# Output stores issued by ACT, and the narrow chunks of a graph kernel laid out without gaps

## The diff under test

The output stores move from SP's instruction stream to ACT's. ACT issues the store of turn b - 1 after its work at pos 8 of turn b, ahead of load_rows, which moves from pos 7 to pos 8. The chunks in raw, a_hi, a_lo and acc are addressed as one contiguous run of tiles x columns elements in each partition, where before each tile of a chunk began at a multiple of 512 columns; this changes addresses only in the last block (272 columns). The array in DRAM has the same order of elements as before.

```diff
+        self.width = self.tiles * self.cols
...
-    raw = sb("raw", [128, RAW, C, R])
-    a_hi = sb("a_hi", [128, SPLIT, C, R], f32r)
-    a_lo = sb("a_lo", [128, SPLIT, C, R], f32r)
-    acc = sb("acc", [128, C, R])
+    raw = sb("raw", [128, RAW, C * R])
+    a_hi = sb("a_hi", [128, SPLIT, C * R], f32r)
+    a_lo = sb("a_lo", [128, SPLIT, C * R], f32r)
+    acc = sb("acc", [128, C * R])
...
-                sp.dma_start(raw[:, st.slot, 0:st.tiles, 0:st.cols], src[:, 0:st.tiles]).then_inc(
-                    raw_loaded[st.slot], 16)
+                sp.dma_start(raw[:, st.slot, 0:st.width], src[:, 0:st.width]).then_inc(raw_loaded[st.slot], 16)
...
-            def store_out(n):
-                sp.wait_ge(res_ready, n + 1)
-                sp.dma_start(out[n], res[:]).then_inc(out_stored, 16)
...
-                if st.turn > NB and st.pos == 8:
-                    store_out(st.b - 1)
-            store_out(NB - 1)
...
-                here = (slice(0, P), slice(0, st.tiles), slice(0, st.cols))
-                nc.scalar.activation(a_hi[:, st.s % SPLIT][here], raw[:, st.slot][here], ACT.Copy).then_inc(
-                    a_hi_ready, 1)
+                nc.scalar.activation(a_hi[:, st.s % SPLIT, 0:st.width], raw[:, st.slot, 0:st.width],
+                                     ACT.Copy).then_inc(a_hi_ready, 1)
...
+            def store_out(n):
+                act.wait_ge(res_ready, n + 1)
+                act.dma_start(out[n], res[:]).then_inc(out_stored, 16)
...
-                if st.p == 2 and st.pos == (st.length - 3 if st.b == 0 else 7):
+                if st.turn > NB and st.pos == 8:
+                    store_out(st.b - 1)
+                if st.p == 2 and st.pos == (st.length - 3 if st.b == 0 else 8):
                     load_rows(st.b)
+            store_out(NB - 1)
...
-                            last = nc.tensor.matmul(out_, feat_f32[0:rows, lo, t], raw[0:rows, st.slot, t, 0:n],
+                            last = nc.tensor.matmul(out_, feat_f32[0:rows, lo, t], raw[0:rows, st.slot, t * n:t * n + n],
```

More of the change, by code:

```diff
@@ L413, in split_chunk @@
                     dve.wait_ge(chunk_used, split_steps[st.s - SPLIT].g + 1)
-                here = (slice(0, P), slice(0, st.tiles), slice(0, st.cols))
-                nc.vector.tensor_tensor(a_lo[:, st.s % SPLIT][here], raw[:, st.slot][here],
-                                        a_hi[:, st.s % SPLIT][here].bitcast(f32), ALU.subtract).then_inc(a_lo_ready, 1)
+                nc.vector.tensor_tensor(a_lo[:, st.s % SPLIT, 0:st.width], raw[:, st.slot, 0:st.width],
+                                        a_hi[:, st.s % SPLIT, 0:st.width].bitcast(f32),
+                                        ALU.subtract).then_inc(a_lo_ready, 1)
             def sum_chunk(st):
-                here = (slice(0, P), slice(0, st.tiles), slice(0, st.cols))
+                here, n = acc[:, 0:st.width], st.cols
                 if st.pos == 0:
@@ L428, in sum_chunk @@
                         dve.wait_ge(rows_summed, st.b)
-                    nc.vector.tensor_tensor(acc[here], raw[:, first.slot][here], raw[:, st.slot][here],
+                    nc.vector.tensor_tensor(here, raw[:, first.slot, 0:st.width], raw[:, st.slot, 0:st.width],
                                             ALU.add).then_inc(summed, 2)
@@ L432, in sum_chunk @@
                 dve.wait_ge(summed, st.g)
-                nc.vector.tensor_tensor(acc[here], acc[here], raw[:, st.slot][here], ALU.add).then_inc(summed, 1)
+                nc.vector.tensor_tensor(here, here, raw[:, st.slot, 0:st.width], ALU.add).then_inc(summed, 1)
                 if st.pos == NB - 1:
                     dve.wait_ge(summed, st.g + 1)
-                    nc.vector.tensor_tensor(acc[:, 0:2, 0:st.cols], acc[:, 0:2, 0:st.cols], acc[:, 2:4, 0:st.cols],
+                    nc.vector.tensor_tensor(acc[:, 0:2 * n], acc[:, 0:2 * n], acc[:, 2 * n:4 * n],
                                             ALU.add).then_inc(folded, 1)
@@ L439, in sum_chunk @@
                     dve.wait_ge(h0_turned, st.b + 1)
-                    nc.vector.tensor_tensor(total[:, 0:st.cols], acc[:, 0, 0:st.cols], acc[:, 1, 0:st.cols],
+                    nc.vector.tensor_tensor(total[:, 0:n], acc[:, 0:n], acc[:, n:2 * n],
                                             ALU.add).then_inc(rows_summed, 1)
@@ L582, in multiply @@
                     for t, rows in enumerate(st.rows):
-                        nc.tensor.matmul(out_, feat[0:rows, lo, t], high[0:rows, t, 0:n],
+                        nc.tensor.matmul(out_, feat[0:rows, lo, t], high[0:rows, t * n:t * n + n],
                                          start=opens and t == 0, stop=False)
-                        last = nc.tensor.matmul(out_, feat[0:rows, hi, t], high[0:rows, t, 0:n],
+                        last = nc.tensor.matmul(out_, feat[0:rows, hi, t], high[0:rows, t * n:t * n + n],
                                                 start=False, stop=False)
@@ L590, in multiply @@
                     for t, rows in enumerate(st.rows):
-                        last = nc.tensor.matmul(out_, feat[0:rows, hi, t], low[0:rows, t, 0:n],
+                        last = nc.tensor.matmul(out_, feat[0:rows, hi, t], low[0:rows, t * n:t * n + n],
                                                 start=False, stop=closes and t == st.tiles - 1)
@@ L674, in blocks @@
         out[:N] = a[lo:hi].T
-        return np.ascontiguousarray(out.reshape(NB, C, P, hi - lo).transpose(0, 2, 1, 3))
+        return np.ascontiguousarray(out.reshape(NB, C, P, hi - lo).transpose(0, 2, 1, 3)).reshape(NB, P, -1)
     arrays = {
```

## The program it belongs to

```python
h = jnp.maximum(_layernorm(x, axis=-1), 0.0)
x = x + relu(adj @ (item_feat @ W_item.T + b_item) + (h @ W_user.T + b_user))
h = jnp.maximum(_layernorm(x, axis=-1), 0.0)
d = rowsum(adj) ** -0.5            # 0 where the sum is 0
x = x + ((d[:, None] * adj * d[None, :]) @ h) @ W.T + b
```

## The kernel as it stood

| | |
|---|---|
| time, median of 3 (lowest to highest) | 2457.42 us (2453.17 to 2457.46) |
| profiled execution: its time, its span | 2455.93 us, 2454.1 us |
| TensorE busy (matmul) | 2382.1 us, 97% |
| DVE busy | 2111.5 us, 86% |
| ACT busy | 1038.8 us, 42% |
| bytes moved, mean rate | 704.58 MB, 287 GB/s |
| queue of the chunk loads | 71.5% of 16 engines' span |
| chain that ended last | PE 85%, DMA 7%, DVE 4%, ACT 2%, issue 2% |
| chunk loads of the last block | 28 of 544.0 KB, 4.6 us to landing; 2 of 408.0 KB, 3.7 us |
| output stores | 20 of 256.0 KB, 3.2 us to landing |

### Profiler output for the unedited kernel

One profiled execution on the slowest core, in us unless ns is written; L12 is line 12 of the kernel. 1 busy time (PEld: TensorE's weight loads), 2 busy tenths in 40 slices (PEclk: granted clock), 3 DMA queues, 4 the chain that ended last, 5 costly groups with the idle time before them and its releaser, 6 DMA issues.

```text
span 2454.1 us, 24607 instructions
## 1 busy us (share of the span) xinstructions
PE 2382.1 (97%) x9544; PEld 1723.1 (70%) x9544; DVE 2111.5 (86%) x1719; ACT 1038.8 (42%) x847; POOL 0.7 (0%) x7
## 2 busy tenths in 40 slices
PE   8999999999999999999999999999998999999998
PEld 4556666666777777777777777787777777767677
DVE  7999999999999989989988988988877777777776
ACT  2232333333334334323323333347665665655554
POOL 0000000000000000000000000000000000000000
PEclk9999999999999999999999999999999999989899
DMA  9878777776667666666667666679889988887886
GB/s 396 324 293 300 297 276 276 271 268 266 248 249 266 232 240 254 237 234 247 244 242 264 238 232 250 215 270 367 365 323 360 354 356 324 339 347 313 331 323 255
DMA packets 129029, 704.58 MB, mean 287 GB/s; under 512 B 13072, under 2 KB 29200, under 8 KB 53776
## 3 DMA queue, kind: packets, MB, share of 16 engines
q1 hardware_dynamic: 112640, 674.72, 71.5%
q10 hardware_dynamic: 16272, 28.29, 3.4%
HBM read 685.21 MB, written 17.74 MB: 286 GB/s over the span
## 4 chain that ended last, share of the span: by engine, by line
PE 85%; DMA 7%; DVE 4%; ACT 2%; issue 2%; SPq 0%; DVEq 0%; ACTq 0%
PE s_ps L575 21%; PE s_ps L583 16%; PE s_ps L591 15%; PE s_ps L585 15%; DMA raw<-adj 6%; PE part_ps L583 5%; PE part_ps L585 5%; PE part_ps L591 5%; ACT a_hi L283 2%; DVE a_lo L415 1%; DVE acc L433 1%; DVE res L526 1%; DMA feat_f<-items 1%; PE nat L628 1%; PE nat L610 1%
## 5 line engine op out<-in xcount | busy, mean ns | idle before, releaser
L415 DVE TENSOR_TENSOR a_lo<-raw,a_hi 128x2048 fp32r<-128x2048 f32 (+2 forms) x491 | 1078.5, 2198 | 301.5 <-ACT a_hi L283 298.1
L283 ACT ACTIVATE a_hi<-raw 128x2048 fp32r<-128x2048 f32 (+2 forms) x491 | 902.2, 1841 | 944.7 <-DMA raw<-adj 282.3
L583 PE MATMUL s_ps<-a_hi,feat 128*128 128x512 f32 (+2 forms) x1924 | 807.6, 421 | 50.9 <-ACT a_hi L283 50.6
L433 DVE TENSOR_TENSOR acc<-acc,raw 128x2048 f32<-128x2048 f32 (+1 forms) x360 | 794.7, 2208 | 11.4 <-DVE acc L433 0.5
L585 PE MATMUL s_ps<-a_hi,feat 128*128 128x512 f32 (+2 forms) x1924 | 752.2, 392 | 0.0
L575 PE MATMUL s_ps<-raw,feat_f 128*128 128x512 f32 (+1 forms) x1312 | 576.5, 587 | 6.1 <-DMA raw<-adj 6.1
L591 PE MATMUL s_ps<-a_lo,feat 128*128 128x512 f32 (+2 forms) x1924 | 532.7, 396 | 10.7 <-DVE a_lo L415 10.2
L583 PEld LDWEIGHTS s_ps<-a_hi,feat 128*128 128x128 f32 (+1 forms) x1924 | 368.7, 192 | 173.5 <-ACT a_hi L283 59.7
L591 PEld LDWEIGHTS s_ps<-a_lo,feat 128*128 128x128 f32 (+1 forms) x1924 | 357.2, 191 | 120.2 <-DVE a_lo L415 26.8
L575 PEld LDWEIGHTS s_ps<-raw,feat_f 128*128 128x128 f32 x1312 | 248.1, 190 | 263.4 <-issue 253.7
L585 PEld LDWEIGHTS s_ps<-a_hi,feat 128*128 128x128 f32 (+1 forms) x1924 | 369.4, 192 | 89.3 <-issue 23.4
(11 more groups left out here) (56 smaller groups left out, 572.2 us busy)
## 6 DMA issues: line engine op xcount, KB each, us to landing
raw<-adj SPq DMA_DIRECT2D x587, 1024.0 KB, 6.8
raw<-adj SPq DMA_DIRECT2D x38, 768.0 KB, 6.1
raw<-adj_last SPq DMA_DIRECT2D x28, 544.0 KB, 4.6
x_and_d<-x1d ACTq DMA_DIRECT2D x20, 258.0 KB, 5.0
x_in<-x_and_d ACTq DMA_DIRECT2D x20, 258.0 KB, 3.4
feat_f<-items SPq DMA_DIRECT2D x20, 256.0 KB, 9.7
x_in<-xs ACTq DMA_DIRECT2D x20, 256.0 KB, 2.9
out<-res SPq DMA_DIRECT2D x20, 256.0 KB, 3.2
```

Of the source, the lines that this page charges most:

```text
L283: nc.scalar.activation(a_hi[:, st.s % SPLIT][here], raw[:, st.slot][here], ACT.Copy).then_inc(a_hi_ready, 1)
L415: nc.vector.tensor_tensor(a_lo[:, st.s % SPLIT][here], raw[:, st.slot][here], a_hi[:, st.s % SPLIT][here].bitcast(f32), ALU.subtract).then ...
L433: nc.vector.tensor_tensor(acc[here], acc[here], raw[:, st.slot][here], ALU.add).then_inc(summed, 1)
L583: nc.tensor.matmul(out_, feat[0:rows, lo, t], high[0:rows, t, 0:n], start=opens and t == 0, stop=False)
```

## On the chip

Run time went down by 3.6%.

The changed kernel took 2367.77 us (median of 4 runs, 2364.33 to 2370.59), the kernel before 2456.68 us (median of 4, 2453.17 to 2457.46): a ratio of 0.964, 95% interval 0.9622 to 0.9659. The profiled execution of after took 2365.57 us with a span of 2363.7 us, 90.4 us shorter than before.

A forecast was written before the change was run, and what follows sets the result against it. From 1700 us on, DMA engines and TensorE were taken to stand close together, DMA bounding a turn at 29 us. Savings of 37, 43, some 3 and 1 us gave 2457 - 84 = 2373 us, 8 times in 10 between 2350 and 2405.

The forecast's parts named there:

- The hole: Once a turn from 1700 us on, no DMA while the loading queue stands at the store; 2144 to 2146 us in one.
- the two small terms: Savings besides the DMA share: some 3 us in the last turn, 1 us from the gapless layout of 30 narrow chunks.
- Other side: In 19 turns the partial sums land some 6 us late, VectorE stands: about 2475 us; chance of slower 0.03.

## Looking back

### Why the prediction was right

The forecast was 2373 us, and 2367.77 us were measured. Its reason was that the queue which loads the adjacency chunks stands each turn at the output store of the turn before, until VectorE has made the result, and that in this time nothing is loaded; without the wait the DMA engines stay busy. This is the main cause, and it is shown: with the store left on the same engine and in the same queue, but four chunk loads later, where its result is always ready, the kernel took 2367.8 us, the same as the changed kernel. With the wait alone put back into the changed kernel, and no store behind it, it took 2416.1 us.

Point by point:

- **The hole is the wait, not the store's bytes or its engine.** Right. Moving the stores to ACT and nothing else gave 2368.5 us. The Trainium skill, page "DMA: Bandwidth & Descriptors", section "Issuing engines are not separate DMA queues", says that transfers issued by different engines still run on the same 16 DMA engines, so that issuing from several saves only issue time. The two runs agree, 2367.8 against 2368.5 us: the change pays since a wait left the loading stream, not since a second queue carries the store.
- **The size: 80 us between 1700 and 2400 us, from a DMA share that rises to 0.97 (84 us with the two small terms).** Somewhat small. The share of whole turns rose to 0.99; in the profiled runs 90.4 us went from 1700 us on, the last turns included. The way of adding up was sound: in that stage the DMA engines were idle for 754.1 x (1 - 0.84) = 121 us before and 663.7 x (1 - 0.97) = 20 us after, and were busy for nearly the same time, 633 and 644 us.
- **"It cannot fall below 29" us a turn, about 30 expected.** This step failed. The turns take 28.27 us. The bound took the busy time of the DMA engines in one stretch of 35 us, 35 x 0.83 = 29.1 us, for the work of a turn. That stretch moved 328 GB/s x 35 us = 11.5 MB, but a turn needs 11.0 MB (nine chunks of 1024 KB and one of 768 KB, the store, x_in and part): the loading queue runs ahead of TensorE, and the stretch held more than one turn's transfers. The old turn after it moved 324 x 33.95 = 11.0 MB in 0.81 x 33.95 = 27.5 us of DMA time, and the new one needs 0.99 x 28.27 = 28.0 us. TensorE, whose ten chunks were counted at 2.72 us each plus the small product of 0.89 us, needs 28.1 us for them, and the new chain is TensorE alone: the two engines are now equally loaded.
- **The clock was noted and left out of the sum.** The prediction put the whole gain down to DMA time, and since idle time of the DMA engines holds all that delays TensorE, the clock's part too, the sum came near without it. On TensorE it was 49.1 us less standing and 41.3 us less busy time; the granted clock rose from 0.95 to 1.00 in this stage, which is worth at most 38 us. With the wait put back alone, the clock stayed at 0.99 and only 48 us were lost. The rest, some 30 us, came back when the store and the reloads of x_in and the partial sums were asked for ahead of the next chunk or level with it, and not behind it (2445.7 us, clock 0.95): the chunk then landed 7.0 us after the result in place of 5.2 us. That the clock is the cause of these 30 us is argued from the sums and not shown by a run of its own. The Trainium skill, page "TensorE: Matmul & The Clock Gate", section "HAM oscillation — how this bites in real kernels", tells of a loop that waits for a DMA in every step and meets the lower clock in every step. The trace of before agrees for most turns, not for all: in the turn at 2139 us TensorE is empty for 3.4 us at 2154 us, then at 0.50 until past 2165 us, and such a fall comes in 14 of the 19 turns.
- **Other side: the partial sums might land too late, 2475 us.** It did not happen. They land later (10.4 us, before 7.7 us), but VectorE waited for them once, 0.8 us. The prediction gave them three chunks of 2.72 us, 8.2 us, and by that they would have been late. In the trace VectorE comes to the sum some 11 us after the request (2106.95 to 2118.2 us, then the wait; a turn later 2135.24 to 2146.41 us without one), so the margin was small.
- **1 us for the gapless layout.** Nothing to be seen: the layout alone gave a ratio of 0.9994, interval 0.9972 to 1.0016.
- **ACT has room to issue the stores.** Right: an issue takes it 0.34 us, its busy time stayed at 1039 us, and the chain passes it for 1%.

### What to carry to other kernels

Here a wait in the instruction stream that prefetches stopped all prefetch behind it. Look in any such stream for anything that waits on a result of the current work; move it to another stream, or later in the same one to a place where its result is always ready. The second costs a few lines and gave the same here (2367.8 us). Where TensorE and the DMA engines are about equally loaded, as here with 28.1 and 28.0 us a turn, no engine has time to spare in which the hole could be made up.

When such a wait cannot be avoided, let the next large load go ahead of the small transfers that the same result releases. All four orders tried here ask for them within about a microsecond. With the chunk load first the wait cost 48 us; with x_in asked for in the same instant as the chunk 53 us; with the store and x_in ahead of the chunk and the partial sums just behind it 55 us; with the partial sums level with it as well 78 us. Why this last small shift costs so much is known only as far as the chunk's landing (7.0 us after the result, before 6.0 us) and the clock go.

### What the runs showed of the hardware

- The granted clock did not fall in proportion to the delay. With the wait in the loading queue it fell in 2 of 19 turns; with the reloads asked for one chunk earlier, level with the first chunk load, in 2; with the store ahead of that load in 4; with both in 11. TensorE's longest stand after a hole was 1.1, 1.0, 1.7 and 2.5 us (medians of the turns). The times were 2416.1, 2420.6, 2422.7 and 2445.7 us.
- The kernels in which the clock fell in most turns scattered far more than the others: 2430 to 2458 us over the runs of before, 2440 to 2457 us with the layout alone, but 2364 to 2371 us for the three kernels without the wait and 2415.5 to 2419.6 us with the wait alone put back. With the layout alone the time followed the clock, from 2440.2 us at 0.990 to 2456.9 us at 0.983.
- With chunks of 8 KB a partition in flight, and the small transfers of 256 KB among them, the DMA engines held 388 to 399 GB/s at a share of 0.99 over stretches of 35 to 400 us.
